# Graph attention by segmented scans over edges in natural order, in place of one-hot matmuls over sorted tiles

## What was changed

Both attention layers now go over the edges in the order in which they come: partition p holds edges 1612p to 1612p+1611, in 1,616 columns (1,612 used). The rows of layer 0 are projected first, and gathered (1,616 indirect DMAs) inside the stage that places the edges, into `gat_nat`; in the middle of these come 49 indirect DMAs that fetch a whole row of targets (1,616 integers) for each of 128 nodes, to find where each node's edges end. `attention_sums` takes 16 columns at a time and keeps a running maximum and a running weighted sum with scans that reset where the target changes; ScalarE makes the fading factors and copies the running states out to DRAM. `attention_carry` joins the partitions, and `read_ends` gathers each node's last state. All 1,616 scatters by source lie beside layer 0's sums. The block build moves ahead of layer 1's sums, and layer 1's 1,612 gathers run beside it on GpSimd, while VectorE takes over the multiplication by the weights for all eight tiles. The pairs of sorted records are loaded from one queue and not from three. A path for edges that are not sorted is changed as well; it is not taken with this input. The diff, cut:

```diff
+ROW = R_GAT + HEADS
+CG = 16
+CGROUPS = COLS // CG
+COLS_IN = 4, 3, 3, 3
...
         read_edges(nc, k, t, src, dst, etype, ew)
-        reorder_by_dst(nc, k, t, attr)
-        place_edges(nc, k, t)
+        reorder_by_dst(nc, k, t, "locals", k.sorted["d"][:, 0:COLS, 1], attr, k.by_local, False)
+        reorder_by_dst(nc, k, t, "windows", t.win["d"][:], k.by_local[:, REC:DREC], k.edges, True)
+        place_and_gather(nc, k, t)
...
+def place_and_gather(nc, k, t):
...
+            def gather(g):
+                s = g % SLOTS
+                if g >= SLOTS:
+                    pool.wait_ge(stored[s], g // SLOTS * 16)
+                for c in range(G):
+                    col = g * G + c
+                    nc.gpsimd.indirect_dma_start(rows[:, s, c, :], None, k.gat_rows, At(k.src[:, col:col + 1], 0)
+                                                 ).then_inc(gathered[s], 16)
+            for g in range(groups // 2):
+                gather(g)
+            pool.wait_ge(kept, 32)
+            pool.wait_ge(ranked, 1)
+            for w in range(REAL_WIN):
+                if w >= 2:
+                    pool.wait_ge(looked, w - 1)
+                nc.gpsimd.indirect_dma_start(seen[w % 2][:], None, k.dsts, At(owner_i[:, w:w + 1], 0)
+                                             ).then_inc(sought[w % 2], 16)
+            for g in range(groups // 2, groups):
+                gather(g)
...
+            rank_edges(nc, k, t, v, c, t.win["s"][:], WIN, k.index[:, 0:COLS], chain, tick)
+            for w in range(REAL_WIN):
+                v.wait_ge(sought[w % 2], (w // 2 + 1) * 16)
+                c.step(nc.vector.tensor_scalar(t.run[:], seen[w % 2][:], nodes[:, w:w + 1], 0.0, ALU.is_le, ALU.add,
+                                               accum_out=within[:, w:w + 1]))
...
-def attention_maxima(nc, k, name):
...
+def attention_sums(nc, k, name, scattered):
...
+        fade = m.sb("fade", [P, R_GAT, CG + 1])
...
+        @block.gpsimd
+        def _(pool):
+            nc.gpsimd.indirect_dma_start(first[:], None, k.er_rows, At(k.lead[:], 0)).then_inc(spread, 16)
+            for w in range(REAL_WIN):
+                nc.gpsimd.indirect_dma_start(k.er_at, At(k.begin_row[:, w:w + 1], 0), k.pair[:, w, :], None
+                                             ).then_inc(spread, 16)
+            if scattered:
+                scatter_by_src(nc, k, pool, m, 0, SCAT // SLOTS)
+            pool.wait_ge(spread, 16 * (REAL_WIN + 1))
+            def load(g):
+                s = g % 3
+                if g >= 3:
+                    sp.wait_ge(taken, g - 2)
+                sp.dma_start(rows[:, s], k.gat_nat[:, g * CG:(g + 1) * CG, :]).then_inc(loaded[s], 16)
...
+            for g in range(CGROUPS):
+                sp.wait_ge(copied, g + 1)
+                sp.dma_start(states[:, g * CG:(g + 1) * CG, :], out[:, g % 2]).then_inc(stored[g % 2], 16)
+                if g + 3 < CGROUPS:
+                    load(g + 3)
...
+            def raise_(g):
+                b = g % 2
+                act.wait_ge(asked, g + 1)
+                if g >= 2:
+                    act.wait_ge(copied, g - 1)
+                    act.wait_ge(taken, g)
+                nc.scalar.activation(work[:, b, FEAT:R_GAT, 1:CG + 1], under[:, b], ACT.Exp).then_inc(raised, 1)
+                if g:
+                    act.wait_ge(summed, g)
+                nc.scalar.activation(fade[:, 0:FEAT, :].rearrange("p (h d) j -> p h d j", h=HEADS),
+                                     gap[:, b].unsqueeze(2).broadcast_to([P, HEADS, DH, CG + 1]), ACT.Exp)
+                nc.scalar.activation(fade[:, FEAT:R_GAT, :], gap[:, b], ACT.Exp).then_inc(faded, 1)
+            def copy_out(g):
+                b = g % 2
+                act.wait_ge(summed, g + 1)
+                if g >= 2:
+                    act.wait_ge(stored[b], g // 2 * 16)
+                nc.scalar.copy(out[:, b, :, R_GAT:ROW].rearrange("p j h -> p h j"), best[:, b, :, 1:CG + 1])
+                nc.scalar.copy(out[:, b, :, 0:R_GAT].rearrange("p j f -> p f j"), work[:, b, :, 1:CG + 1]
+                               ).then_inc(copied, 1)
+            raise_(0)
+            for g in range(CGROUPS):
+                if g + 1 < CGROUPS:
+                    raise_(g + 1)
+                copy_out(g)
...
+            def scores(g):
+                b, s = g % 2, g % 3
+                cols = slice(g * CG, (g + 1) * CG)
+                turn = lambda a: a.rearrange("p j h -> p h j")
+                v.wait_ge(loaded[s], (g // 3 + 1) * 16)
+                c.did(nc.vector.tensor_add(raw[:, b], turn(rows[:, s, :, FEAT:R_GAT]), turn(er[:, cols, :])))
+                c.did(nc.vector.tensor_scalar(reset[:, b, :, 1:CG + 1],
+                                              k.keep[:, cols].unsqueeze(1).broadcast_to([P, HEADS, CG]), -1.0, BIG,
+                                              ALU.add, ALU.mult))
+                if g:
+                    c.did(nc.vector.tensor_copy(score[:, b, :, 0], best[:, 1 - b, :, CG]))
+                else:
+                    c.did(nc.vector.memset(score[:, b, :, 0], -BIG))
+                c.wait()
+                c.step(nc.vector.scalar_tensor_tensor(score[:, b, :, 1:CG + 1], raw[:, b], SLOPE, raw[:, b],
+                                                      ALU.mult, ALU.max))
+                if g >= 2:
+                    v.wait_ge(copied, g - 1)
+                c.step(nc.vector.tensor_tensor_scan(flat(best[:, b]), flat(reset[:, b]), flat(score[:, b]), 0.0,
+                                                    ALU.add, ALU.max))
+                if g >= 2:
+                    v.wait_ge(faded, g - 1)
+                c.did(nc.vector.tensor_sub(drop[:, b], best[:, b, :, 0:CG], best[:, b, :, 1:CG + 1]))
+                c.step(nc.vector.tensor_sub(under[:, b], score[:, b, :, 1:CG + 1], best[:, b, :, 1:CG + 1]))
+                nc.vector.scalar_tensor_tensor(gap[:, b, :, 1:CG + 1], drop[:, b], 0.0, reset[:, b, :, 1:CG + 1],
+                                               ALU.min, ALU.add).then_inc(asked, 1)
+            def sums(g):
+                b, s = g % 2, g % 3
+                cols = slice(g * CG, (g + 1) * CG)
+                v.wait_ge(raised, g + 1)
+                c.did(nc.vector.tensor_mul(exw[:, b], work[:, b, FEAT:R_GAT, 1:CG + 1].rearrange("p h j -> p j h"),
+                                           k.sorted_w[:, cols].unsqueeze(2).broadcast_to([P, CG, HEADS])))
+                if g:
+                    c.did(nc.vector.tensor_copy(work[:, b, :, 0], work[:, 1 - b, :, CG]))
+                else:
+                    c.did(nc.vector.memset(work[:, b, :, 0], 0.0))
+                c.wait()
+                c.step(nc.vector.tensor_mul(work[:, b, 0:FEAT, 1:CG + 1].rearrange("p (h d) j -> p j h d", h=HEADS),
+                                            rows[:, s, :, 0:FEAT].rearrange("p j (h d) -> p j h d", h=HEADS),
+                                            over(exw[:, b], DH)))
+                v.sem_inc(taken, 1)
+                v.wait_ge(faded, g + 1)
+                nc.vector.tensor_tensor_scan(flat(work[:, b]), flat(fade[:]), flat(work[:, b]), 0.0,
+                                             ALU.mult, ALU.add).then_inc(summed, 1)
+            scores(0)
+            for g in range(CGROUPS):
+                if g + 1 < CGROUPS:
+                    scores(g + 1)
+                if g:
+                    v.wait_ge(summed, g)
+                sums(g)
...
+def attention_carry(nc, k, name):
...
+def read_ends(nc, k, name):
...
+            for w in range(REAL_WIN):
+                nc.gpsimd.indirect_dma_start(k.acc[:, w, :], None, k.states, At(k.end_row[:, w:w + 1], 0)
+                                             ).then_inc(got_in, 16)
...
 def build_blocks(nc, k, locals_, owners, weights):
...
                 free = sp.value_load(plan[0:1, bass.ds(g * WORDS + 2, 1)], min_val=1, max_val=BANKS + RING)
                 sp.wait_ge(zeroed, free)
                 sp.sem_inc(opened, 1)
-            each_group(sp, body, VISIT_GROUPS)
+                if gathers:
+                    n = COLS_IN[s]
+                    sp.wait_ge(gathered[s], u * (16 * n) + 16 * n)
+                    sp.sem_inc(stick, 1)
+                    sp.dma_start(k.gat_nat[:, bass.ds(u * per + sum(COLS_IN[:s]), n), :], rows[:, s, 0:n]
+                                 ).then_inc(saved[s], 16)
...
         @block.gpsimd
         def _(pool):
...
-                to = col_hot[:, s, 0:POOL_SHARE, :]
-                nc.gpsimd.tensor_tensor(to, to, wide(weights, g, 0, POOL_SHARE), ALU.mult).then_inc(weighted, 1)
-            each_group(pool, body, VISIT_GROUPS)
+            for u in range(turns):
+                for s, n in enumerate(COLS_IN):
+                    if u:
+                        pool.wait_ge(saved[s], u * 16)
+                    for c in range(n):
+                        col = u * per + sum(COLS_IN[:s]) + c
```

(166 more changed lines are left out.)

602 lines of the change are left out of this document (298 added, 304 removed).

## The program it belongs to

```python
def gat_layer(h, src, dst, ew, W, al, ar, b, n_nodes):
    feat = (h @ W).reshape(n_nodes, H, Dh)
    el = jnp.sum(feat * al[None], axis=-1)
    er = jnp.sum(feat * ar[None], axis=-1)
    e = jax.nn.leaky_relu(el[src] + er[dst], NEG_SLOPE)
    m = jax.ops.segment_max(e, dst, num_segments=n_nodes)
    ex = jnp.exp(e - m[dst])
    s = jax.ops.segment_sum(ex, dst, num_segments=n_nodes)
    a = ex / jnp.maximum(s[dst], 1e-20) * ew[:, None]
    out = jax.ops.segment_sum(a[:, :, None] * feat[src], dst, num_segments=n_nodes)
    return jax.nn.elu(out + b.reshape(1, H, Dh)).reshape(n_nodes, H * Dh)
...
x = _layernorm(x + gat(gat(x)))          # attention, two layers
x = _layernorm(x + bilinear(x))          # two sparse products with the edge weights
x = _layernorm(x + mean_of_normed(x))    # edge attributes enter here
x = _layernorm(x + relations(x))         # eight edge types
```

## Where the time went without the edit

| what | us |
|---|---|
| time, median of three runs | 16356.17 |
| profiled execution / its span | 16337.2 / 16335.6 |
| PE / DVE / ACT / POOL busy in the span | 10975.5 / 9687.6 / 4651.9 / 9816.4 |
| sort of the edges, tables, first projection | 0 to 760 |
| attention, layer 0: maxima; sums; rest of the scatters | 760 to 2930; to 4080; to 4200 |
| end of layer 0, projection of layer 1 | 4200 to 4340 |
| attention, layer 1: maxima; sums; rest of the scatters | 4340 to 6520; to 7640; to 7745 |
| norm, list of visits | 7745 to 8040 |
| block build | 8040 to 10020 |
| the three other layers | 10020 to 16335 |

### Its profile

How to read it: one execution, slowest core, us unless ns; L and a number is a source line. 1 busy time by engine, 2 the same in 40 slices (tenths; PEclk the granted TensorE clock), 3 DMA queues, 4 the chain that set the end, 5 groups by cost and what they waited for, 6 DMA issues and landing times. The chain is left out here.

```text
span 16335.6 us, 285840 instructions
## 1 busy us (share of the span) xinstructions
PE 10975.5 (67%) x65730; PEld 8114.8 (50%) x65731; DVE 9687.6 (59%) x23939; ACT 4651.9 (28%) x10784; POOL 9816.4 (60%) x9354
## 2 busy tenths in 40 slices
PE   0199999666499999775277777889454455555554
PEld 0144444566244444664266667889344444355553
DVE  7777777888477777886699997320333333311112
ACT  0011110222011110221233331000466664466665
POOL 3177777788577776887255553000477775477775
PEclk9999999999555555998699999899666666655555
DMA  2133333333133333332111123568233332311123
GB/s 33 34 108 108 109 109 109 100 107 101 51 109 109 109 109 99 109 107 74 54 81 81 80 82 123 192 214 285 65 80 80 80 80 52 94 53 53 53 53 48
DMA packets 1083765, 1540.44 MB, mean 94 GB/s; under 512 B 650047, under 2 KB 729620, under 8 KB 1083294
## 3 DMA queue, kind: packets, MB, share of 16 engines
q1 hardware_dynamic: 713166, 906.33, 17.7%
q0 software_dynamic: 283264, 472.18, 12.0%
q10 hardware_dynamic: 87120, 159.09, 2.5%
HBM read 1089.44 MB, written 443.79 MB: 94 GB/s over the span
## 5 line engine op out<-in xcount | busy, mean ns | idle before, releaser
L869 POOL DMA_INDIRECT maxima_rows<-gat_rows,maxima_slot_index x3456 | 3261.7, 944 | 1299.0 <-issue 980.5
L1142 POOL DMA_INDIRECT mean_rows<-nodes,mean_slot_index x1728 | 1630.6, 944 | 2079.5 <-DMA mean_slot_index<-top_index 1553.2
L941 DVE TENSOR_REDUCE maxima_tile_best<-maxima_ps_z 128x4 f32<-128x512 f32 x3456 | 2351.8, 680 | 10.6 <-PE maxima_ps_z L922 9.7
L644 POOL DMA_INDIRECT rec_s<-top_sorted_s,top_index x1616 | 1982.5, 1227 | 559.4 <-issue 491.9
L919 PE MATMUL maxima_ps_z<-top_ident,maxima_hide 128*128 128x512 bf16 x3456 | 2088.0, 604 | 182.8 <-issue 156.7
L1142 POOL DMA_INDIRECT relate_rows<-nodes,relate_slot_index x1728 | 1630.4, 943 | 867.7 <-issue 525.4
L922 PE MATMUL maxima_ps_z<-maxima_scores,top_pick 12*128 12x128 bf16 x13824 | 2079.0, 302 | 0.0
L922 PEld LDWEIGHTS maxima_ps_z<-maxima_scores,top_pick 12*128 12x128 bf16 x13824 | 1167.2, 125 | 1499.5 <-issue 1499.5
L1262 PE MATMUL mean_ps_sum<-mean_msg,mean_hot 128*128 128x192 f32 x3456 | 1076.6, 498 | 1194.4 <-ACT mean_msg L1186 1188.1
L2038 PE MATMUL build_ps<-build_col_hot,build_row_hot 128*128 128x128 f32 x8160 | 1409.9, 328 | 589.1 <-DVE build_col_hot L1985 395.6
L1966 POOL TENSOR_TENSOR build_col_hot<-build_col_hot,visits_weights 128x768 f32<-128x768 f32 x510 | 1125.4, 2207 | 903.1 <-DVE build_col_hot L1980 903.1
(11 more groups left out here) (316 smaller groups left out, 17697.1 us busy)
## 6 DMA issues: line engine op xcount, KB each, us to landing
spread_chunks<-blocks SPq DMA_DIRECT2D x686, 448.0 KB, 4.2
gat_edges<-maxima_rows SPq DMA_DIRECT2D x432, 528.0 KB, 2.8
attend_rows<-gat_edges SPq DMA_DIRECT2D x432, 528.0 KB, 3.4
blocks<-build_stage ACTq DMA_DIRECT2D x301, 512.0 KB, 2.6
maxima_rows<-gat_rows,maxima_slot_index POOLq DMA_INDIRECT x3456
mean_rows<-in_edge_attr SPq DMA_DIRECT2D x864, 64.0 KB
mean_rows<-nodes,mean_slot_index POOLq DMA_INDIRECT x1728
relate_rows<-nodes,relate_slot_index POOLq DMA_INDIRECT x1728
```

What stands on the lines that cost most here:

```text
L644: nc.gpsimd.indirect_dma_start(k.rec_s.rearrange("p t r -> (p t) r"), At(k.index[:, col:col + 1], 0), k.sorted["s"][:, col, :], None).then ...
L869: nc.gpsimd.indirect_dma_start(rows[:, s, t, :], None, k.gat_rows, At(slot_index[:, s, t:t + 1], 0)).then_inc(gathered[s], 16)
L941: nc.vector.tensor_reduce(tile_best[:, s % 2, t // 2, t % 2, :], ps_z[:, t % 4], AX, ALU.max).then_inc(reduced, 1)
L1142: nc.gpsimd.indirect_dma_start(gathers[:, s, t, :], None, table, At(slot_index[:, s, t:t + 1], 0)).then_inc(gathered[s], 16)
```

## Measured

Run time went up by 3.4%.

The kernel with the change took 16902.84 us (median of four runs, 16901.55 to 16913.13); the kernel before, timed beside it, 16346.53 us. The ratio is 1.034, with a 95% interval of 1.0322 to 1.0358: slower by 556 us, where I had forecast 400 us less. The profiled execution's span is 16901.6 us.

What follows compares the result with a forecast made beforehand. The changed part was taken as stages with one limit each (TensorE, VectorE or GpSimd). Removing 6845 us and adding 6475 gave a gain of 370; predicted 15950 us, 15400 to 16450 at 8 in 10.

Steps and rivals of the forecast that it cites:

- That the maxima passes go, with their work on TensorE and VectorE: Attention layers before: nearly all from 760 to 4200 and 4340 to 7745 us is removed, 6845 us together.
- Layer 0's sums in 2370 us, as scatters go at 64 in 100 us beside VectorE: Layer 0's sums carry all 1616 scatters, 64 per 100 us beside VectorE's multiplies and 79 alone: about 2370 us.
- The build at +540 us, with gathers at 64 in 100 us: Block build: VectorE needs 1880 us, but 1612 gathers at 64 per 100 us take 2520, +540 over 1980.
- Layer 1's sums at 14.4 us a group: Layer 1's sums: a chain in each of 101 groups, 14.4 us each, 1450 us, 1525 with the spreading of scores.
- Layer 0's gathers in the sort at +1820 us: Sort stage: 1616 gathers at 81 per 100 us (1995 us) and 49 long-row fetches at 5 us, against about 430.
- Carries and ends at +220 us: Both attention layers: carries and the reading of ends add 220 us.
- The strongest way to slower, a group of 20 us by the strides, near 16600: Attention sums: strided scans and copies make a group 20 us, long-row fetches are slower; near 16600 us, slower at 0.17.
- may keep 81 per 100 us: Build and scans: gathers beside them may hold 81 per 100 us, which gains 700 to 900 us in all.

## Looking back

### Why the prediction was wrong

**The main cause of the slower time is that VectorE's instructions with two operands in SBUF hold up GpSimd's indirect DMAs, and the change puts its gathers and scatters beside such instructions.** With an operand of layer 0's and layer 1's long multiply and scan moved to PSUM, and nothing else changed, the scatters fell from 1361 to 965 ns each and the kernel from 16902.84 to 16238.98 us, under the 16326.41 us of the kernel before. With VectorE's one-hot instructions gone from the build, its gathers fell from 1381 to 947 ns and the kernel to 16180.91 us (one run); that two operands are the reason there too is argued from the instructions' form. Against 0.945 to 0.96 us undisturbed, the hold-up comes to some 640 us on the scatters (1616 x 396 ns) and 700 on the build's gathers, and to an estimated 185 on the first layer's gathers (1616 x (1061 - 947) ns), a share which no run took away. Each of the first two alone is more than the 556 us that the change lost.

The Trainium skill, page "SBUF — State Buffer", section "Who interferes with whom", says that a VectorE instruction with two SBUF inputs contends with a GpSimd instruction that reads SBUF, and that one with a single SBUF input does not, outside certain modes. On this the traces agree: 4.73 us for a scatter under a scan with both operands in SBUF, 0.96 with one of them in PSUM. What of an indirect DMA it is that meets VectorE's second operand, the reading of its indices or something else, no run here shows.

Two groups of the kernel before, and the reduction that ran beside the first, are what the first two points rest on:

```profile
L869 POOL DMA_INDIRECT maxima_rows<-gat_rows,maxima_slot_index x3456 | 3261.7, 944 | 1299.0 <-issue 980.5
...
L941 DVE TENSOR_REDUCE maxima_tile_best<-maxima_ps_z 128x4 f32<-128x512 f32 x3456 | 2351.8, 680 | 10.6 <-PE maxima_ps_z L922 9.7
L644 POOL DMA_INDIRECT rec_s<-top_sorted_s,top_index x1616 | 1982.5, 1227 | 559.4 <-issue 491.9
```

Point by point:

- *That the maxima passes go, with their work on TensorE and VectorE:* right. TensorE loses 5377 us of busy time. But those passes were as long as their gathers (81 in 100 us, GpSimd at 75.6%), and the gathers stay. In the maxima passes the longest of the 3456 gathers took 1057 ns, though VectorE was 74% busy: its long instruction there was a reduction that reads PSUM. The change moves the gathers from the one stage in which nothing disturbed them to stages in which much does.
- *Layer 0's sums in 2370 us, as scatters go at 64 in 100 us beside VectorE:* this is the step that failed. I took the rate of the old sums for the rate beside any VectorE work, and had no term for an indirect DMA that stands still until a VectorE instruction ends. The delay goes by the length of the single instruction: the old sums' instructions of 1.2 us made the scatters 1227 ns on average, the new ones of 3.8 and 4.8 us 1361 for the whole stage, and 50 in 100 us while the sums last. The stage took 2754 us, some 385 more than the forecast.
- *The build at +540 us, with gathers at 64 in 100 us:* that the gathers slow down beside VectorE and set the stage was right, the size off, by the same step: 59 to 61 in 100 us, 2772 us, +789. VectorE does not multiply without a pause there; 977 us of its idle time end with a TensorE product, and 963 us of TensorE's with SyncE, which waits for the gathers. The stage is the gathers' in any case.
- *Layer 1's sums at 14.4 us a group:* the chain was read rightly (fading factors, copy out, small steps, multiply, scan, none of them overlapped), the sizes of two were off: a group took 16.42 us. Multiply and copy step by 68 bytes between neighbours and cost 3785 and 3960 ns for an estimated 2450 and 2200; written and read without steps they took 2292 and 1893. The stage was 1746 us for 1525.
- *Layer 0's gathers in the sort at +1820 us:* nearly right, +1935 (my own terms, 1995 + 245 - 430, add to 1810). I took 81 in 100 us throughout; beside the ranking it fell to 38. The 49 fetches of long rows were cheap: they went out within 172 us (1490.6 to 1662.8), where I had put 245.
- *Carries and ends at +220 us:* right (+183 with the stages between).
- *The strongest way to slower, a group of 20 us by the strides, near 16600:* strides were slow and cost 445 us, so this rival saw a real price that my sum lacked. But they are not enough: with them gone the kernel took 16457.47 us (one run), still 131 us slower than before.

Between the sum that I forecast (-370 us) and the measured one (+551) lie 921 us: 750 in the three stages with indirect DMAs (115 + 386 + 249), 208 in layer 1's sums, and -37 in the rest. So the range failed mainly for one reason: I let the rate of the indirect DMAs move only to the good side ("may keep 81 per 100 us") and gave no price to a rate below 64, though nothing in the rows bounded it there.

### What to carry to other kernels

Work that an engine does off the critical path is free only if the engines beside it leave it alone: price GpSimd's indirect DMAs beside each stage by which operands VectorE's long instructions have there, not by VectorE's busy share. Where such DMAs must run beside a long multiply or scan, put one of its operands in PSUM if there is room; here that cost VectorE nothing (4831 ns against 4833) and turned a loss of 3.4% into a gain of 0.5%. And when a pass is removed that is as long as its gathers, look for where the gathers go before counting the gain.

### What was not expected of the hardware

- The hold-up is not a slower pace but a stop until the VectorE instruction ends: 0.96 us free, 3.39 us under a multiply of 3.79 us, 4.73 us under a scan of 4.83 us. Of the 1616 scatters of the change 1410 took at most 1.2 us and the other 206 more than 3. VectorE's busy share does not tell the price: at 63% with long instructions 50 scatters went out in 100 us, at 88% with the short ones of the old sums 64. VectorE itself did not slow down: its 202 long multiplies took 3782 to 3790 ns, in layer 0 with scatters beside them and in layer 1 without.
- Two operands in SBUF are not the whole rule. In the stage of layer 0's gathers, 25 gathers that began under a `tensor_scalar` with one SBUF input (1.04 to 1.09 us) took 1.60 us in place of 0.95; 73 that began under one that also writes out its accumulator (1.90 us) were not held (0.94 to 0.95 us).
- A step of 68 bytes between neighbouring numbers cost VectorE's multiply 1.65 times (3785 ns over 2292, writing) and ScalarE's copy about 2.0 times for each element (3960/2112 over 1893/2048 ns, reading).
